# Attention: the layer norm moved into the projection stage

### What is the reference?

```python
def _layernorm(x, axis=-1, eps=1e-05):
    m = jnp.mean(x, axis=axis, keepdims=True)
    v = jnp.var(x, axis=axis, keepdims=True)
    return (x - m) / jnp.sqrt(v + eps)

def _L0_attn_b_ref(x, W_dq, W_uq, W_dkv, W_uk, W_uv, W_o):   # x is _layernorm(x)
    c_q = x @ W_dq
    Q = (c_q @ W_uq).reshape(Bx, Sx, N_HEADS, D_K)
    c_kv = x @ W_dkv
    K = (c_kv @ W_uk).reshape(Bx, Sx, N_HEADS, D_K)
    V = (c_kv @ W_uv).reshape(Bx, Sx, N_HEADS, D_K)
    scores = jnp.einsum('bqhd,bkhd->bhqk', Q, K) / math.sqrt(D_K)
    ...
```

### What was edited?

One stage takes the place of two. `attention_project` now loads blocks of x itself into three buffers (`xin`), VectorE takes their statistics and normalises them, TensorE transposes each chunk into one PSUM bank (`p_xt`), and ScalarE copies it to SBUF (`xt`), where the compression reads it. Two blocks are normalised before the loop over chunks. Within the loop VectorE takes the statistics of block n/2 + 2 in even chunks, between `rest` and `third`, and normalises it in the odd chunk that follows. TensorE transposes chunk n + 2 at the head of chunk n, ahead of the products of chunk n. The PSUM tile of v has one buffer where it had two. The layer norm pass and its `xt` stores are gone from the attention layer.

```diff
-def attention_project(nc, sem, xt_dram, qk_dram, v_dram, W_dq, W_dkv, W_uq, W_uk, W_uv):
+def attention_project(nc, sem, x_dram, qk_dram, v_dram, ident_dram, W_dq, W_dkv, W_uq, W_uk, W_uv):
...
+        XIN = 3
+        ident = sb("ident", [P, P])
         down, up = sb("down", [P, DH, 2 * DC]), {n: sb("up_" + n, [P, D]) for n in "qkv"}
+        xin, xln = [sb(f"xin{i}", [P, BT, D]) for i in range(XIN)], pair("xln", [P, BT, D])
+        ln_stats, mv, gate = pair("ln_stats", [P, BT, 6]), pair("mv", [P, BT, 2]), sb("gate", [P, 1])
+        var_eps, rstd, ln_tmp = pair("var_eps", [P, BT]), pair("rstd", [P, BT]), sb("ln_tmp", [P, BT])
         xt, ct = pair("xt", [P, DH, CH]), pair("ct", [P, CH])
         parts = {n: pair("parts_" + n, [P, 3, DH, CH], BF16) for n in "qk"}
         rest = {n: pair("rest_" + n, [P, DH, CH]) for n in "qk"}
         v = pair("v", [P, AH // HG, 2, HG, VC])
 
-        p_c = [ctx.enter_context(nc.psum_tensor(f"ap_p_c{u}", [P, 512], F32)) for u in range(2)]
-        p_up = {n: [ctx.enter_context(nc.psum_tensor(f"ap_p_{n}{u}", [P, DH, CH], F32)) for u in range(2)] for n in "qkv"}
-        up_zero, weights, v_ones = sem("ap_up_zero"), sem("ap_weights"), sem("ap_v_ones")
+        p_xt, p_v = pb("p_xt", [P, DH, CH]), pb("p_v", [P, DH, CH])
+        p_c = [pb(f"p_c{u}", [P, 512]) for u in range(2)]
+        p_up = {n: [pb(f"p_{n}{u}", [P, DH, CH]) for u in range(2)] for n in "qk"}
...
-            def load(n):
-                above(sp, s["c_ready"], n - 1)
-                sp.dma_start(xt[n % 2][:], xt_dram[n, :, :, :]).then_inc(xt_loaded[n % 2], 16)
-
+            def load(m):
+                above(sp, s["xln_ready"], m - XIN + 1)
+                sp.dma_start(xin[m % XIN][:], rows[:, m * BT:(m + 1) * BT, :]).then_inc(x_loaded[m % XIN], 16)
+
+            load(0)
+            sp.dma_start(ident[:], ident_dram).then_inc(ident_loaded, 16)
             for i, w in enumerate((W_dq, W_dkv)):
                 sp.dma_start(down[:, :, i * DC:(i + 1) * DC], w.rearrange("(h p) c -> p h c", p=P)).then_inc(weights, 16)
-            load(0)
             load(1)
             sp.wait_ge(up_zero, ONE + 3)
             sp.dma_start(up["q"][0:DC, :], W_uq).then_inc(weights, 16)
...
-                if n + 3 < NCH:
-                    load(n + 3)
+                if u == 0 and n // 2 + XIN < NBLK:
+                    load(n // 2 + XIN)
...
+            def transpose(n):
+                pe.wait_ge(s["xln_ready"], ONE + n // 2 + 1)
+
+                above(pe, s["xt_copied"], n)
+                for t in range(2):
+                    for h in range(DH):
+                        last = nc.tensor.transpose(p_xt[:, h, t * P:(t + 1) * P],
+                                                   xln[n // 2 % 2][:, n % 2 * 2 + t, h * P:(h + 1) * P], ident[:])
+                last.then_inc(s["xt_ready"], 1)
+
             def compress(n):
-                pe.wait_ge(xt_loaded[n % 2], ONE + (n // 2 + 1) * 16)
+                pe.wait_ge(s["xt_copied"], ONE + n + 1)
 
                 above(pe, s["c_copied"], n - 1)
                 for h in range(DH):
                     last = nc.tensor.matmul(p_c[n % 2][:, 0:CH], down[:, h, :], xt[n % 2][:, h, :], start=h == 0, stop=h == DH - 1)
                 last.then_inc(s["c_ready"], 1)
 
+            pe.wait_ge(ident_loaded, ONE + 16)
+            transpose(0)
             pe.wait_ge(weights, ONE + 80)
             compress(0)
+            transpose(1)
             for n in range(NCH):
                 u = n % 2
+                if n + 2 < NCH:
+                    transpose(n + 2)
                 if n + 1 < NCH:
                     compress(n + 1)
                 pe.wait_ge(s["c_copied"], ONE + n + 1)
...
-                above(pe, s["v_copied"], n - 1)
+                above(pe, s["v_copied"], n)
                 for t in range(2):
-                    last = nc.tensor.matmul(p_up["v"][u][:, t, :], ct[u][:, t * P:(t + 1) * P], up["v"][:], start=True, stop=True)
+                    last = nc.tensor.matmul(p_v[:, t, :], ct[u][:, t * P:(t + 1) * P], up["v"][:], start=True, stop=True)
                 last.then_inc(s["v_ready"], 1)
...
+            def root(m):
+                act.wait_ge(s["var_ready"], ONE + m + 1)
+                nc.scalar.activation(rstd[m % 2][:], var_eps[m % 2][:], ACT.Sqrt).then_inc(s["root_ready"], 1)
+
+            def copy_xt(n):
+                act.wait_ge(s["xt_ready"], ONE + n + 1)
+
+                above(act, s["c_ready"], n - 1)
+                nc.scalar.copy(xt[n % 2][:], p_xt[:]).then_inc(s["xt_copied"], 1)
+
             def copy_compressed(n):
                 act.wait_ge(s["c_ready"], ONE + n + 1)
 
                 above(act, s["v_ready"], n - 1)
                 nc.scalar.copy(ct[n % 2][:], p_c[n % 2][:, 0:CH]).then_inc(s["c_copied"], 1)
 
+            root(0)
+            root(1)
+            copy_xt(0)
+            copy_xt(1)
+            copy_compressed(0)
             act.wait_ge(v_ones, ONE + 2)
-            copy_compressed(0)
             for n in range(NCH):
                 u = n % 2
+                if n + 2 < NCH:
+                    copy_xt(n + 2)
 
                 above(act, stored[u], n // 2 * STORES)
                 for name in "qk":
...
-                    last = nc.scalar.copy(v[u][:, :, t, :, 0:DK], p_up["v"][u][:, t, :].rearrange("p (g h c) -> p g h c", h=HG, c=DK))
+                    last = nc.scalar.copy(v[u][:, :, t, :, 0:DK], p_v[:, t, :].rearrange("p (g h c) -> p g h c", h=HG, c=DK))
                 last.then_inc(s["v_copied"], 1)
                 for name in "qk":
                     act.wait_ge(s["rest_" + name], ONE + n + 1)
                     nc.scalar.copy(parts[name][u][:, 1, :, :], rest[name][u][:]).then_inc(s["second_" + name], 1)
+                if u == 0 and n // 2 + 2 < NBLK:
+                    root(n // 2 + 2)
 
         @block.vector
         def _(dve):
+            chain = Chain(dve, s["ln_steps"])
+
+            def statistics(m):
+                dve.wait_ge(x_loaded[m % XIN], ONE + (m // XIN + 1) * 16)
+
+                above(dve, s["xln_ready"], m - 1)
+                for t in range(BT):
+                    chain.mark(nc.vector.bn_stats(ln_stats[m % 2][:, t, :], xin[m % XIN][:, t, :]))
+                chain.wait()
+                nc.vector.memset(gate[:], 0.0)
+                for t in range(BT):
+                    chain.mark(nc.vector.bn_aggr(mv[m % 2][:, t, :], ln_stats[m % 2][:, t, :]))
+                chain.wait()
+                nc.vector.tensor_scalar_add(var_eps[m % 2][:], mv[m % 2][:, :, 1], LN_EPS).then_inc(s["var_ready"], 1)
+
+            def normalise(m):
+                dve.wait_ge(s["root_ready"], ONE + m + 1)
+                chain.link(newton_reciprocal(nc, chain, rstd[m % 2][:], rstd[m % 2][:], var_eps[m % 2][:], ln_tmp))
+
+                above(dve, s["xt_ready"], 2 * (m - 1))
+                for t in range(BT):
+                    last = nc.vector.tensor_scalar(xln[m % 2][:, t, :], xin[m % XIN][:, t, :], mv[m % 2][:, t, 0:1],
+                                                   rstd[m % 2][:, t:t + 1], ALU.subtract, ALU.mult)
+                last.then_inc(s["xln_ready"], 1)
+
             for u in range(2):
                 nc.vector.memset(v[u][:, :, :, :, DK:DK + 1].rearrange("p g t h c -> p (g t h) c"), 1.0).then_inc(v_ones, 1)
+            statistics(0)
+            normalise(0)
+            statistics(1)
+            normalise(1)
             for n in range(NCH):
-                u = n % 2
+                u, ahead = n % 2, n // 2 + 2
                 for name in "qk":
                     dve.wait_ge(s["first_" + name], ONE + n + 1)
 
                     above(dve, s["third_" + name], n - 1)
                     nc.vector.scalar_tensor_tensor(rest[name][u][:], p_up[name][u][:], scale[name], parts[name][u][:, 0, :, :],
                                                    ALU.mult, ALU.subtract).then_inc(s["rest_" + name], 1)
+                if ahead < NBLK:
+                    if u == 0:
+                        statistics(ahead)
+                    else:
+                        normalise(ahead)
                 for name in "qk":
                     dve.wait_ge(s["second_" + name], ONE + n + 1)
                     nc.vector.tensor_tensor(parts[name][u][:, 2, :, :], rest[name][u][:], parts[name][u][:, 1, :, :],
                                             ALU.subtract).then_inc(s["third_" + name], 1)
-
...
-        layer_norm_pass(nc, sem, "aa_ln_", x_dram, xt_dram, ident_dram)
-        attention_project(nc, sem, xt_dram, qk_dram, v_dram, W_dq, W_dkv, W_uq, W_uk, W_uv)
+        attention_project(nc, sem, x_dram, qk_dram, v_dram, ident_dram, W_dq, W_dkv, W_uq, W_uk, W_uv)
```

More of the change, by code:

```diff
@@ L1473, in pair, with pb @@
             return [sb(f"{name}{u}", shape, dt) for u in range(2)]
+        def pb(name, shape):
+            return ctx.enter_context(nc.psum_tensor("ap_" + name, shape, F32))
+        XIN = 3
+        ident = sb("ident", [P, P])
```

(25 more changed lines are left out.)

### Where does the old version spend its time?

The page is one execution under the profiler, slowest core; times in us unless marked ns, Lnnn a source line. Parts: engine busy times, 40 slices in busy tenths (PEclk is TensorE's granted clock), DMA queues, the critical chain, the costliest instruction groups (busy, mean ns, idle before and its releaser), DMA issues. The chain is left out here.

```text
span 3677.3 us, 76054 instructions
## 1 busy us (share of the span) xinstructions
PE 3219.9 (88%) x29442; PEld 2259.3 (61%) x29442; DVE 2965.3 (81%) x8984; ACT 1570.9 (43%) x2139; POOL 676.5 (18%) x353
## 2 busy tenths in 40 slices
PE   3998479999999986679999999997379999999997
PEld 2886357778787875533333333333257787878786
DVE  5443799999999995578888888881589999999996
ACT  1221244444444431435666565665144444444441
POOL 0000023333333332020000000000013333333333
PEclk6998699999999998779999999998689999999999
DMA  5534500000000002772212112002700000000000
GB/s 176 190 103 140 205 7 10 19 10 19 10 19 16 13 13 70 215 133 48 48 34 39 31 40 47 6 7 81 263 11 10 10 19 10 19 17 13 19 7 16
DMA packets 210450, 198.92 MB, mean 54 GB/s; under 512 B 50422, under 2 KB 186934, under 8 KB 209718
## 3 DMA queue, kind: packets, MB, share of 16 engines
q1 hardware_dynamic: 208182, 192.61, 19.1%
q10 hardware_dynamic: 1920, 1.57, 0.3%
HBM read 125.25 MB, written 68.49 MB: 53 GB/s over the span
## 5 line engine op out<-in xcount | busy, mean ns | idle before, releaser
L521 PE MATMUL f_p_route<-f_x_w,f_y_hot 128*128 128x64 f16 x8192 | 901.2, 194 | 87.4 <-DVE f_weighted L793 76.0
L545 PE MATMUL f_p_out<-f_kout,f_hidden 128*128 128x256 f16 x6144 | 857.3, 274 | 17.7 <-POOL f_hidden L450 16.3
L534 PE MATMUL f_p_hid<-f_xtc,f_kin_t 128*128 128x256 f16 x6144 | 854.6, 273 | 4.7 <-ACT f_hidden L633 4.6
L450 POOL TENSOR_TENSOR f_hidden<-f_weighted,f_hidden 128x1024 f16<-128x1024 f32 x256 | 612.4, 2392 | 1278.2 <-DVE f_x_w L783 1273.9
L1920 DVE TENSOR_REDUCE at_part_max<-at_p_ring 128x1 f32<-128x512 f32 (+3 forms) x1280 | 705.3, 602 | 115.1 <-PE at_p_ring L1791 73.8
L521 PEld LDWEIGHTS f_p_route<-f_x_w,f_y_hot 128*128 128x128 f16 x8192 | 693.3, 98 | 136.5 <-issue 111.0
L545 PEld LDWEIGHTS f_p_out<-f_kout,f_hidden 128*128 128x128 f16 x6144 | 603.2, 98 | 197.8 <-issue 118.6
L1901 ACT ACTIVATE at_prob<-at_p_s 128x1024 f32<-128x1024 f32 (+3 forms) x640 | 546.6, 895 | 379.2 <-PE at_p_s L1841 189.8
L534 PEld LDWEIGHTS f_p_hid<-f_xtc,f_kin_t 128*128 128x128 f16 x6144 | 602.0, 98 | 78.5 <-issue 10.7
L638 ACT CAST f_hidden<-f_weighted 128x1024 f16<-128x1024 f32 x256 | 343.3, 1341 | 591.7 <-DVE f_weighted L793 591.7
L633 ACT ACTIVATE f_hidden<-f_p_hid 128x512 f32<-128x512 f32 x512 | 301.5, 595 | 431.8 <-PE f_p_hid L534 431.2
(11 more groups left out here) (251 smaller groups left out, 3194.7 us busy)
## 6 DMA issues: line engine op xcount, KB each, us to landing
at_q<-qk SPq DMA_DIRECT2D x42, 256.0 KB, 4.5
at_k<-qk SPq DMA_DIRECT2D x42, 256.0 KB, 4.3
f_ln_xin<-x SPq DMA_DIRECT2D x16, 512.0 KB, 6.2
xt<-f_ln_xt SPq DMA_DIRECT2D x32, 256.0 KB, 5.9
f_kin_t<-kin_t SPq DMA_DIRECT2D x8, 1024.0 KB, 7.8
f_xt_in<-xt SPq DMA_DIRECT2D x32, 256.0 KB, 2.8
f_kout<-kout_parts SPq DMA_DIRECT2D x8, 1024.0 KB, 7.7
f_xres<-x SPq DMA_DIRECT2D x32, 256.0 KB, 2.7
```

The lines of the kernel that those rows point to most:

```text
L450: nc.gpsimd.tensor_tensor(lo, weighted[s % WR], hi, ALU.subtract).then_inc(lo_ready, 1)
L521: last = nc.tensor.matmul(p_route[:, t, :], y_hot[:, s % HR, t // PAIR, :, t % PAIR], x_w[:, s % HR, half, t // PAIR, :, t % PAIR], start= ...
L534: last = nc.tensor.matmul(p_hid[g % 2][:, xp % 2, :], kin_t[:, a, dh, xp * P:(xp + 1) * P], xt[slot][:, b, dh, :], start=i % 6 == 0, stop= ...
L545: last = nc.tensor.matmul(p_out[:, u, :], parts[slot][:, xp, u * P:(u + 1) * P, a], kout[:, b, xp, :], start=g == 0 and i == 0, stop=xp == ...
```

### How fast was the old version?

| | |
|---|---|
| time, median of three runs | 3678.22 us (3677.75 to 3678.83) |
| the profiled execution: its own time, its span | 3679.11 us, 3677.3 us |
| busy over the span | TensorE 3219.9 us (88%), VectorE 2965.3 us (81%), ScalarE 1570.9 us (43%) |
| layer norm pass, loads of x issued from | 1445.88 us |
| projection, first memset from | 1495.91 us |
| attention units, first memset from | 1581.04 us |

### What did the forecast say?

No engine was taken as full; transfers paced the old projection. 43 us won at the start less 19 us lost in the loop gave 24 to 25 us, hence 3653 us, range 3638 to 3671 us.

### Did it help?

The kernel needs nearly the same time, 0.39% less.

The changed kernel took 3665.84 us, the median of five runs (3664.74 to 3667.20), beside 3678.22 us for the kernel before (3676.82 to 3679.66): a ratio of 0.9961, 95% interval 0.9950 to 0.9972. It is faster by 12.4 us.

What follows compares the result with a forecast made beforehand.

Steps and rivals of the forecast that it cites:

- The start: From the stage's begin to the first split of q: an estimated 24 us, that split near 1465 not 1508.4 us, 43 us won.
- The wait in the loop: Even chunks: TensorE waits for a normalised block ahead of the products; VectorE, with 1.4 us of splits left, idles some 2 us.
- the size of the pair: Loop: 12 us a pair where 8.8 us stood, in the six pairs that normalise, about 19 us lost.
- Its own two terms: VectorE in each pair: 2.6 us a chunk plus about 4.4 us of layer norm, 9.6 us; then some 2 us idle.
- an alternative: TensorE falls to clock 0.50, its 3.5 us a chunk becoming about 7; no gain, 3682 us; within 0.2% given 0.08.
- The transfers: Projection loop: bytes under it stay, x loaded where xt was, as large; chunks before came at about 4.4 us, paced by transfers.

Runs made afterwards that it cites:

- the second comparison: The unaltered changed kernel timed again beside the kernel before: 3660.10 us beside 3679.64 us, ratio 0.9951 (0.9937 to 0.9964).

### Why was the prediction right in its direction and too large?

The main cause of the outcome: running layer norm and projection as one stage takes 42.2 us off ahead of the loop, since only two of eight blocks are normalised before the first product and the second stage's own start is gone, and the loop gives 22.8 us back. Of these, 12.2 us come from the order of TensorE's list, which puts a transpose that waits for VectorE ahead of products that are ready: with that transpose moved behind the products the loop took 83.2 us and not 95.4 us. The other 10.6 us stayed, with the work of the layer norm in the loop; what of them is VectorE's work and what the transfers beside it isn't shown. The stage went from 140.4 to 121.0 us; the times went from 3678.2 to 3665.8 us in the first comparison and from 3679.6 to 3660.1 us in the second.

- *The start.* 43 us were forecast to go, 42.2 us went. Two blocks, one after the other, were priced at some 4.7 us each and took 4.6 us; the low clock in the start-up, 0.50 by the granted clock, was counted.
- *The wait in the loop.* Forecast: TensorE holds back the products of the even chunk until a block is normalised, and VectorE then idles some 2 us. It was so: TensorE waits 3.42 us in each pair of chunks (one block of 512 tokens), and VectorE idled 1.96 us where the clock stayed up. Moving that transpose behind the products, with all work kept, shortened the stage by 12.9 us, to a pair of 10 us, and the kernel took 3649.7 us.
- *The step that failed* is the size of the pair, forecast as 12 us. Its own two terms, 9.6 us of VectorE's work and 2 us idle, add to 11.6 us, and where the clock stayed up the pair did take 11.4 us. What the sum put at nothing is the fall of the clock: it was held for an alternative in which the clock falls in every pair, the stage gains nothing and the time is 3682 us. It came in part. Four of the six waits in the loop were followed by a stretch at the lower clock, in which the products behind the wait took up to 1.91 us for 1.03 us; pairs of that kind took 13.1 us. The mean from wait to wait was 12.4 us, the granted clock over the whole loop 0.91, and the loop gave back 22.8 us, not 19 us. With TensorE kept busy in the wait by matmuls whose result is not used, every pair took 11.6 us, the loop gave back 18.2 us, and the stage took 116.4 us: 24.0 us less than before, where 24 to 25 us were forecast. So the missing term is the clock: 4.6 us, which are a part of the 12.2 us above, since with the transpose moved the clock stayed up in the pairs too.
- *The rest of the difference* between 19.4 us in the stage and 12.4 us in the first medians is most likely no effect of the change: the unchanged code took between 3531.8 and 3544.4 us in eight traces, and the second comparison of the same two kernels showed 19.5 us. That none of it belongs to the change isn't shown. That 3665.8 us still lies inside the forecast range of 3638 to 3671 us owes something to the width of that range.
- *The transfers.* The forecast let the bytes under the loop stand, and indeed about as many moved (20.5 MB before, 19.2 MB now), but they held the loop no longer: ScalarE's wait for stores fell from 19.8 to 1.7 us. Keeping the transposed features in SBUF alone, with two stages as before, shortened the stages by 9.8 us, to 130.6 us. How much of the 19.4 us that part is worth in the merged stage isn't shown: 5.2 of the 9.8 us came out of a loop that waited for stores, and the merged loop hardly does.

The Trainium skill ("TensorE: Matmul & The Clock Gate", section "Part 1: The HAM clock gate") says that the throttled state is the default and that activity releases it. The traces agree as far as they go: the granted clock was 0.50 in the start-up, where TensorE had stood idle, and 1.00 over all pairs once the wait was filled. With the wait left idle both came, a pair at 1.00 and a pair at 0.87 one after the other, each begun behind a wait of 3.42 us.

### What carries over to other kernels?

When two stages are merged, an engine with one list in order must not meet the merged stage's new wait ahead of work that is ready: put the waiting instruction behind that work, here worth 12.9 us of stage time, two thirds of what the merge itself won. A wait on TensorE costs its length and can cost the slower clock behind it, here after four waits of six and 4.6 us in all, so price both, and price the clock as a share of the turns, not as all or nothing. Where a stage is under 4% of the span, read the gain from the stage's own stretch in the trace, which repeated within 0.5 us here, and only then from the medians.

### What did the runs show of the hardware that was not expected?

The same wait of 3.42 us was followed by full clock twice and by a slower stretch four times within one execution of one loop; no instruction differed. In both further traces of the same kernel it was again four of six, and not the four of the first trace. Taking the loads of 2 KB for each partition away from beside the stores freed less time than bytes: the loop moved 17.1 MB (254 GB/s for 67.4 us) and not 20.5 MB (282 GB/s for 72.6 us), 16% less, and was only 7% shorter. Whether loads are cheaper by the byte, or something other than the transfers held the loop then (the DMA share was 0.89), wasn't tried. And the code outside the stage, the same in every kernel, differed by up to 12.6 us of some 3540 us between traces, as much as the first measured gain; the granted clock is seen to differ in one of its stages (0.94 and 0.89), but whether that is the whole of it wasn't tried.
